# Conditioned sequence kernel: where the first tile's shift comes from, and when the up weights are asked for

**Profile.** How to read it: one execution, slowest core, us unless ns; L and a number is a source line. 1 busy time by engine, 2 the same in 40 slices (tenths; PEclk the granted TensorE clock), 3 DMA queues, 4 the chain that set the end, 5 groups by cost and what they waited for, 6 DMA issues and landing times.

```text
span 2676.3 us, 36177 instructions
## 1 busy us (share of the span) xinstructions
PE 2580.3 (96%) x12881; PEld 2006.5 (75%) x12912; DVE 1389.1 (52%) x2147; ACT 1152.8 (43%) x2107; POOL 942.8 (35%) x913
## 2 busy tenths in 40 slices
PE   5899999999999979999999997999999999999998
PEld 4677677777777758888888875787788778877886
DVE  4644444444434457777777776445732453264225
ACT  4222222222222156666666774554454345343333
POOL 2121111211211234444444543775434333443333
PEclk7899999999999999999999998999999999999999
DMA  6367666576664241111211213665575547554643
GB/s 253 100 161 173 166 160 167 154 180 158 158 177 91 67 138 60 60 59 63 74 59 59 88 55 134 244 235 180 191 241 200 180 163 256 188 193 150 227 173 122
DMA packets 337024, 398.48 MB, mean 149 GB/s; under 512 B 215216, under 2 KB 219312, under 8 KB 334960
## 3 DMA queue, kind: packets, MB, share of 16 engines
q1 hardware_dynamic: 336480, 395.86, 47.5%
q10 hardware_dynamic: 400, 0.72, 0.1%
HBM read 304.04 MB, written 75.69 MB: 142 GB/s over the span
## 4 chain that ended last, share of the span: by engine, by line
PE 89%; DVE 4%; DMA 2%; POOL 2%; issue 1%; ACT 1%; SPq 1%; ACTq 0%; DVEq 0%; POOLq 0%
PE bank L1966 22%; PE bank L136 18%; PE bank L138 17%; PE bank L137 17%; PE bank L700 4%; PE bank L1190 4%; PE bank L688 2%; PE bank L1228 1%; PE bank L1270 1%; PE bank L1288 1%; DMA a_raw_up_raw<-in_up_t 1%; DVE c_s_lo L1823 1%; DVE c_al L1863 1%; PE bank L679 1%; PE bank L1944 0%
## 5 line engine op out<-in xcount | busy, mean ns | idle before, releaser
L136 PE MATMUL bank<-a_up_hi,a_h_hi 128*128 128x512 f32 x1024 | 411.3, 402 | 5.1 <-DVE a_up_lo L529 2.7
L138 PE MATMUL bank<-a_up_hi,a_h_lo 128*128 128x512 f32 x1024 | 400.9, 392 | 0.0
L137 PE MATMUL bank<-a_up_lo,a_h_hi 128*128 128x512 f32 x1024 | 400.9, 391 | 0.0
L1966 PE MATMUL bank<-c_u_hi,c_w_hi 128*128 128x512 f32 x896 | 358.3, 400 | 14.6 <-ACT c_u2s L1689 5.9
L1966 PE MATMUL bank<-c_u_lo,c_w_hi 128*128 128x512 f32 x896 | 355.1, 396 | 0.0
L1966 PE MATMUL bank<-c_u_hi,c_w_lo 128*128 128x512 f32 x896 | 354.8, 396 | 0.0
L536 DVE TENSOR_TENSOR a_hidden<-bank,a_hidden 128x512 f32<-128x512 f32 x128 | 88.5, 691 | 461.6 <-PE bank L138 461.6
L408 ACT ACTIVATE a_hidden<-bank 128x512 f32<-128x512 f32 x128 | 76.5, 598 | 435.7 <-PE bank L138 428.0
L136 PEld LDWEIGHTS bank<-a_up_hi,a_h_hi 128*128 128x128 f32 x1024 | 193.7, 189 | 52.7 <-issue 5.0
L1584 POOL TENSOR_TENSOR c_s<-c_s,c_g 128x512 f32<-128x512 f32 x64 | 83.0, 1296 | 409.9 <-ACT c_g L1693 409.9
L138 PEld LDWEIGHTS bank<-a_up_hi,a_h_lo 128*128 128x128 f32 x1024 | 193.4, 189 | 41.9
(11 more groups left out here) (202 smaller groups left out, 5302.1 us busy)
## 6 DMA issues: line engine op xcount, KB each, us to landing
a_ring<-in_gen_t SPq DMA_DIRECT2D x128, 512.0 KB, 5.4
c_d_raw<-in_out_t SPq DMA_DIRECT2D x128, 256.0 KB, 5.5
c_w_hi<-w_dram SPq DMA_DIRECT2D x48, 512.0 KB, 3.7
c_w_lo<-w_dram SPq DMA_DIRECT2D x48, 512.0 KB, 5.5
c_w_hi<-w_dram SPq DMA_DIRECT2D x48, 384.0 KB, 4.3
c_w_lo<-w_dram SPq DMA_DIRECT2D x48, 384.0 KB, 6.2
gen_dram<-a_stage SPq DMA_DIRECT2D x128, 128.0 KB, 6.7
w_dram<-c_w_hi SPq DMA_DIRECT2D x16, 896.0 KB, 4.6
```

The source lines that it names most:

```text
L136: nc.tensor.matmul(out, a[0], b[0], start=first, stop=False)
L137: nc.tensor.matmul(out, a[0], b[1], start=False, stop=False)
L138: return nc.tensor.matmul(out, a[1], b[0], start=False, stop=last)
L1966: done = nc.tensor.matmul(to[:, :], w[u % 2][:, m, part], x[n][:, c, :], start=first and c + i == 0, stop=c == 1 and i == 2, skip_group_ch ...
```

**Old kernel.**

| What | Before |
|---|---|
| median of three runs | 2681.14 us |
| profiled execution, its span | 2678.18 us, 2676.3 us |
| TensorE busy | 2580.3 us (96%) |
| TensorE's share of the chain that ended last | 89% |
| TensorE busy and granted clock, 0 to 38 us | 14.36 us, 0.67 |
| granted clock, 38 to 60 and 120 to 160 us | 0.88, 1.00 |
| `weights_hi` of blocks 0, 1, 2, 3 starts at | 17.83, 29.36, 37.52, 52.93 us |
| `weights_lo` of blocks 0, 1, 2, 3 starts at | 22.49, 38.72, 43.88, 56.58 us |
| first tile times the squared weight, by GpSimd | at 13.41 us, 1.27 us |
| shift added by GpSimd | at 21.87 us, 1.26 us |
| first tile's square, its normalization by ScalarE | at 32.88 us, at 34.52 us (0.72 us) |
| first transposes on TensorE | at 35.38 us, 1.08 us |
| four copies that make the upper half of h, by ScalarE | at 36.50 us, 1.14 us |

**Task.**

```python
# block L0: layer norm, shift by a row that depends on the sequence's condition
out = (x - mean) * rsqrt(var + 1e-5) * weight + bias
out = out + tanh(cond @ lin_w.T + lin_b)[:, None, :]
x = out * weight + bias
# block L1: RMS norm, scaled per sequence, gated MLP with a quantized down product
h = x * ((cond @ norm_w.T + 1.0)[:, None, :] * rsqrt(mean(x * x) + 1e-6))
val, gate = split(h @ up_w.T)              # 512 -> 2 x 2048
h = val * gelu(gate)
x = act_quant(h) @ weight_quant(down_w).T + x
# blocks L2 (adapter with generated weights) and L3 (attention, SwiGLU) follow
```

**Change tried.** A matmul with a column of the identity as its stationary operand, repeated 128 times, copies row 0 of the rows to all 128 partitions of bank 5 (`gen_bank[1]`). VectorE adds that bank to the first tile, in place of GpSimd's add of the loaded shift. ScalarE does the first tile's square and normalization before upper half 0; upper half 1 comes after the upper half of h. SyncE asks for all four up blocks without a wait and waits for the first shift's landing before it overwrites that buffer.

```diff
+    s_first_shift = s_row
 ...
                 wait(sp, s["x0"], t, 1, 1)
+                if t.i == 0:
+                    sp.wait_ge(s_shift[0], 16)
                 sp.dma_start(shift[n.slot(2)][:, :], ...)
 ...
                 load_x(Tile(0, 1))
-                sp.wait_ge(s_shift[0], 16)
             sp.dma_start(up_raw[:, j, :, :, :], a["up_t"][j, :, :, :, :]).then_inc(g.landed[j], 16)
 ...  GpSimd
-            wait(pool, s["xw"], t, 1, 1)
-            wait_slot(pool, s_shift, t, 1)
-            nc.gpsimd.tensor_tensor(x0 ..., shift ..., ALU.add).then_inc(s["x0"], 1)
+            if t.i:
+                wait(pool, s["xw"], t, 1, 1)
+                wait_slot(pool, s_shift, t, 1)
+                nc.gpsimd.tensor_tensor(x0 ..., shift ..., ALU.add).then_inc(s["x0"], 1)
 ...  ScalarE
+        def first_weights():
+            weights_hi(0)
+            act.wait_ge(s_rows_stored, 16)
+            for t in range(2):
+                act.dma_start(shift[t][:, :], g.row_dram[0, t, :].unsqueeze(0).to_broadcast([P, D]))\
+                    .then_inc(s_shift[t], 16)
 ...  in body, after the normalization of tile n
+            if t.i == -1:
+                first_weights()
 ...  in body, after the upper half of h
             if t.i == -1:
+                weights_hi(1)
                 weights_hi(2)
 ...  ahead of the loop: the same weights_hi(0), shift loads and weights_hi(1) are taken out
 ...  VectorE
         layer_norm(first_tile)
+        dve.wait_ge(s_first_shift, 4)
+        wait(dve, s["xw"], first_tile, 1, 1)
+        nc.vector.tensor_tensor(x0[0][:, :], gen_bank[1][:, :], x0[0][:, :], ALU.add).then_inc(s["x0"], 1)
         conditions()
         weights_lo(0)
         h_lower(first_tile)
 ...  TensorE, between the row matmuls and the features
+            pe.wait_ge(s_rowc, 4)
+            pe.wait_ge(s_ident, 1)
+            nc.tensor.matmul(gen_bank[1][:, :], g.ident[0:NT, 0:1].to_broadcast([NT, P]), row_out[:, 0, :],
+                             start=True, stop=True).then_inc(s_first_shift, 1)
```

More of the change, by code:

```diff
@@ L377, in body @@
                 .then_inc(s["xw"], 1)
-            wait(pool, s["xw"], t, 1, 1)
-            wait_slot(pool, s_shift, t, 1)
-            nc.gpsimd.tensor_tensor(x0[t.slot(LOOP)][:, :], x0[t.slot(LOOP)][:, :], shift[t.slot(2)][:, :],
-                                    ALU.add).then_inc(s["x0"], 1)
+            if t.i:
+                wait(pool, s["xw"], t, 1, 1)
+                wait_slot(pool, s_shift, t, 1)
+                nc.gpsimd.tensor_tensor(x0[t.slot(LOOP)][:, :], x0[t.slot(LOOP)][:, :], shift[t.slot(2)][:, :],
+                                        ALU.add).then_inc(s["x0"], 1)
             wait(pool, s["ss"], t, 1, 1)
@@ L469, in _ @@
         act.dma_start(g.row_dram.rearrange("v b d -> b v d"), row_out[:, :, :]).then_inc(s_rows_stored, 16)
[L470 to L475, removed]
         run(body, -1)
@@ L721, in _ @@
         features()
-        pe.wait_ge(s_ident, 1)
         pe.wait_ge(s_feature_ready, 1)
```

**Outcome.** Change in run time: -0.38%.

| What | Before | After |
|---|---|---|
| median | 2681.14 us (5 runs) | 2670.04 us (5 runs, 2666.32 to 2673.14) |
| ratio, 95% interval | | 0.9962, 0.9950 to 0.9973 |
| profiled execution, its span | 2678.18 us, 2676.3 us | 2672.15 us, 2670.3 us |
| first up product starts | 38.86 us | 29.33 us |
| tile 1's statistics start on VectorE | 43.05 us | 34.14 us |

By the ratio the kernel is faster by 0.38%, which is 10.2 us with 7.2 to 13.4 as its interval (the two medians differ by 11.1 us); the forecast was 8.1.

A forecast was written before the change was run, and what follows sets the result against it. Bound by the chain to the first tile's lower half of h, then TensorE: features end near 23.3 us, plus conditions 1.0, lower half 0 4.92, lower half of h 1.13, first product near 30.6. Forecast 2673.0 us, range 2669.0 to 2677.5.

The forecast's parts named there:

- counting the gain from the first product alone: Whole kernel: the first up product starts 8.2 us earlier, and nearly all of that reaches the end.
- the first product: First up product on TensorE: can start near 30.6 us instead of 38.86, 8.2 us earlier.
- the broadcast matmul: TensorE, after the rows finish at 12.88 us: takes about a third of the three row products, 1.5 us.
- the features: TensorE, behind the broadcast: start slips from 12.85 to about 14.6 us; with 8.74 us they end near 23.3.
- lower half 0: VectorE, after features and conditions: takes 4.92 us, with the transposes and upper half of h hiding beside it.
- the later waits: TensorE's waits for magnitudes and ternary weights, 4.8 and 5.7 us, move along with the first tile and do not grow.
- the lower halves: VectorE's lower halves, after the first product: move by the same 8 us.
- The feared way to a loss: Start: rows' store or shift loads crawl beside three more blocks; store landing at 36 us means about 2682 us.

**Why the prediction was right.**

The prediction said 2673.0 us, 8.1 us less; measured were 2670.04 us, a ratio of 0.9962 (0.9950 to 0.9973), 10.2 us less. The direction and most of the size held; one step, counting the gain from the first product alone, did not. In what follows, upper half j is ScalarE's rounded copy of up-weight block j, lower half j what VectorE's subtraction leaves, and the first product the first matmul that uses them.

**The main cause.** The first tile no longer stands behind block 1. Before, ScalarE made upper half 1, for which block 1 had to land (29.36 us), ahead of the first tile's square and normalization, and the shift came over DRAM; VectorE makes lower half 1 only behind the first tile's lower half of h, which was over at 38.81 us. In the changed kernel that was over at 29.28, and lower half 1 started at 29.80 instead of 38.72 us, 8.9 us earlier; upper half 1, itself 3.2 us earlier (26.13 instead of 29.36), was ready only half a microsecond late for it. Tile 1's statistics stand behind lower half 1 on VectorE (34.14 instead of 43.05), then come GpSimd's steps, tile 1's square, upper half 3 and lower half 3 (47.65 instead of 56.58), for which TensorE waits 2.7 us in both kernels. Behind that wait the products went on at 52.13 us instead of 61.06, again 8.9 us earlier, and the last residual of phase A was 8.7 us earlier (954.0 against 962.7).

**The first product.** Forecast near 30.6, measured 29.33 us, 9.5 ahead of 38.86. Two terms were too long: the broadcast matmul took 1.20 us, not 1.5 (the features began at 14.18, not at 14.6), and lower half 0 took 4.41, not 4.92. The terms as given also add up to 30.4 and not 30.6. The 4.92 of the kernel before held half a microsecond of waiting for GpSimd's add (21.87 to 23.13) that ran as it began (22.49); the change took that add away. In one thing the sum had luck: it took over the features' 8.74 us from the kernel before, where they were not on the path, and this execution had the same; in eight profiled executions they took 6.09 to 8.74 us, and on the new path such a difference moves the first product.

**Wrong: that the gain is counted from the first product.** The prediction did ask whether the later waits keep their distance from it, and expected the lower halves to move by the same 8 us; it gave no case in which they would not. In the changed kernel both moved together, which is why the count came out. With the requests for up blocks 1 to 3 put back behind the first shift the product started at 27.29 us, 2.0 us earlier than in the changed kernel, but lower half 1 waited for block 1, tile 1's statistics came 2.6 us later, and the kernel gained 5.6 us (3.2 to 8.3) and not the 11.6 that its first product was ahead. The fourth column is the first up product behind the first tile's lower half 3, where TensorE takes up its work again (61.06 us before).

| Kernel | first product | tile 1's statistics | products go on | last residual of phase A | whole kernel, by ratio |
|---|---|---|---|---|---|
| before | 38.86 | 43.05 | 61.06 | 962.7 | |
| changed | 9.5 ahead | 8.9 ahead | 8.9 ahead | 8.7 ahead | 10.2 less |
| changed, requests late | 11.6 ahead | 6.3 ahead | 6.3 ahead | 7.2 ahead | 5.6 less |
| changed, ScalarE's old order | 5.9 ahead | 5.9 ahead | 5.9 ahead | 5.9 ahead | 4.6 less |
| before, ScalarE's new order alone | 5.7 ahead | 3.2 ahead | 3.2 ahead | 3.2 ahead | 1.6 less |
| the same, lower half 0 behind GpSimd's add | 6.1 ahead | 3.6 ahead | 3.6 ahead | 4.8 ahead | 3.8 less, one run |
| before, new order and early requests, no broadcast | 0.4 ahead | 2.1 behind | 2.1 behind | 2.7 behind | 3.2 more |
| changed, upper half 3 directly behind upper half 2 | 9.0 ahead | 8.4 ahead | 9.9 ahead | 10.4 ahead | 11.2 less |

The last residual follows the fourth column within 1.2 us in every row, and misses the first product by up to 4.4. Tile 1's statistics give the fourth column to 0.1 us wherever upper half 3 stands behind tile 1's square; where it does not, in the last row, they do not. That row's order change also took TensorE's 2.7 us wait for lower half 3 away, but a wait of 2.3 us for tile 1's normalization came in its place, and the products went on only 1.0 us before those of the changed kernel. What remains between the fourth column and the fifth was not traced in every row. In the changed kernel the lead at tile 2's statistics was only 7.3 us (62.15 against 69.49), as TensorE's granted clock was 0.50, its 1.2 GHz level, for 6.1 us after the wait and only for 2.8 before the change; later the wait for the ternary weights took 4.6 us instead of 5.7.

**The parts.** The change has three: ScalarE's order, the early requests, the broadcast. Of these only the order was tried alone, and it gave 1.6 us with no clear sign; the requests alone and the broadcast alone were not run. With the order left out 4.6 us (2.1 to 7.2) of the 10.2 remained, with the early requests left out 5.6 (3.2 to 8.3); by the last residual of phase A it was 5.9 and 7.2 us of 8.7, so the share of each is not settled. Leaving out the broadcast turns the gain into a loss of 3.2 us (0.5 to 5.6). The broadcast keeps the first tile off two slow ways. Loaded beside four up blocks, the shift reached GpSimd at 31.17 us instead of 21.87. Loaded as before, its add fell into VectorE's lower half 0 and took 5.35 us instead of 1.26. With the broadcast all of GpSimd's steps for the first tile are over at 17.24 us, 6.6 us before lower half 0 begins.

**Right: the later waits move along.** TensorE's waits for the magnitudes and the ternary weights of the quantized down product were to move with the first tile and not to grow. They were 4.8 and 4.6 us, and 4.8 and 5.7 before.

**The feared way to a loss.** It was that the store of the rows would land as late as 36 us beside the blocks and hold up ScalarE. It did slow down, 8.8 us instead of 5.6, but landed at 21.8 us, as ScalarE ended upper half 0 (21.68), and cost nothing. In the kernel without the broadcast, where the first tile waits for store and load, the same slowness gave the loss.

**Open.** Between phase A's last residual and the first scaling of phase C the profiled executions took 906 to 908 us in four kernels (the one before, the one with late requests, the one with upper half 3 early, and the one with lower half 0 behind the add) and 910 to 911 in the other four, with no pattern in the edits. Granted clocks differ there: from 960 to 980 us it was 0.86 and 0.83 in the changed kernel's two stretches of 10 us, and 1.00 in both with the requests late. That the clock makes the difference is not shown. The difference is of the size by which executions of one kernel differ, and it leaves open whether the changed kernel's true gain is 8.7 us or somewhat more; 8.7 lies inside the interval.

**What to carry to other kernels.**

In a pipelined start, ask which instruction the next tile stands behind on its engine, not only when the first product begins: a lead at the product is lost again where a later weight block is waited for. Large requests moved forward slowed the small transfers beside them here (5.6 to 8.8 us, 3.3 to 11.8 us); with a small transfer on the critical path they ended in a loss, and they paid once it had left it. A forecast that reorders engines should lay VectorE's long two-operand subtractions beside every GpSimd step: even a one-column step waited for their end, and three of the edits here made a meeting of the two that the kernel they started from did not have. When a wait is taken away, look at which one takes its place and at the granted clock before the whole difference is put down to it.

**What the runs showed of the hardware that was not expected.**

GpSimd's steps and VectorE's 128x4096 subtraction hold each other up, whichever comes second. GpSimd's one-column step took 4.28 us (35.12 to 39.40) in the changed kernel beside lower half 2 (34.96 to 39.35), and one of the same shape 0.19 us at 44.18; its 128x512 add took 5.35 us beside a subtraction in two kernels and 1.26 to 1.31 otherwise. The other way round, VectorE's subtraction took 4.92 us where GpSimd's add had begun 0.6 us before it, and 4.39 to 4.43 in the others. The Trainium skill, SBUF — State Buffer, section "Who interferes with whom", says that a VectorE instruction with two inputs in SBUF contends with a GpSimd instruction that reads SBUF, that the ports they share are an exclusive lock, and that the order of issue decides which of the two blocks. The traces agree in all these cases: the one-column steps ended 0.05 us after the subtraction, and the add 1.1 us after it, which is nearly its whole time alone.

A DMA that stands behind an activation in ScalarE's program was issued while that activation still ran: at 18.25 us, with the activation at 17.35 to 20.95, in the changed kernel with late requests, once the store that it waited for had landed.

A small transfer on ScalarE's queue is slowed by large ones on SyncE's, but does not stand behind them all: the 192 KB store took 8.8 us beside four blocks that kept the DMA engines busy to about 38 us, 5.6 beside one block. The Trainium skill, DMA: Bandwidth & Descriptors, section "Queues, rings and completion order", has each DMA engine take turns between the queues that have work for it; the landing at 21.8 us agrees.
